# Two-layer graph network on one core: last h2 tile deferred, maxima moved, second rows through TensorE, fillers ahead of the first z

### What does this kernel compute?

```python
h = relu(layernorm(x))
# gat_layer, 8 heads of 768 features
h = (x @ W).reshape(n, H, C)
alpha_s, alpha_d = einsum('nhc,hc->nh', h, a_s), einsum('nhc,hc->nh', h, a_d)
e = leaky_relu(alpha_s[src] + alpha_d[dst], 0.2)
m = segment_max(e, dst)
e = exp(e - m[dst])
alpha = e / (segment_sum(e, dst)[dst] + 1e-16)
out = segment_sum(h[src] * alpha, dst) + b
# then elu, and the second layer's product with W2 (8 * 768 -> 768)
```

### Which lines change?

The last h2 tile of a unit is issued after the next unit's z tiles instead of at the unit's end (not over the seam between the two halves). The maxima for the unit after next move from the end of a unit to its step 6, and the spreading of the rows to step 7. The rows of unit 1 are turned by TensorE in unit 0's z, and unit 0's first terms read the rows in PSUM. TensorE gets 24 and 12 products whose results are not used ahead of the first z. Preparation of one w_low in unit 0 comes a step earlier, ahead of the zeroing of h2; one W2 preparation comes later; the last eight chunks of edges, instead of four, are multiplied bank by bank at the end of the counting; the initial semaphore settings of VectorE come first.

```diff
-        W2_AT = {0: 0, 1: 1, 9: 2, 10: 3, 11: 4, 12: 5}
+        W2_AT = {0: 0, 7: 1, 9: 2, 10: 3, 11: 4, 12: 5}
         P_AT = {2: 0, 3: 1, 4: 2, 5: 3, 8: 4, 9: 5, 10: 6, 11: 7}
-        USUAL = (W1_AT, W2_AT, P_AT, 12, 13)
-        FIRST = ({7: 2, 8: 3, 9: 4, 10: 5}, {7: 0, 8: 1, 9: 2, 10: 3, 11: 4, 12: 5},
-                 {6: 0, 7: 1, 8: 2, 9: 3, 10: 4, 11: 5, 12: 6, 13: 7}, 14, 15)
+        USUAL = (W1_AT, W2_AT, P_AT, 12, 13, 6, 7)
+        FIRST = ({6: 2, 8: 3, 9: 4, 10: 5}, {7: 0, 8: 1, 9: 2, 10: 3, 11: 4, 12: 5},
+                 {6: 0, 7: 1, 8: 2, 9: 3, 10: 4, 11: 5, 12: 6, 13: 7}, 14, 15, None, None)
+        SECOND = (W1_AT, W2_AT, {4: 0, 5: 1, 6: 2, 7: 3, 8: 4, 9: 5, 10: 6, 11: 7}, 12, 13, 13, 13)
...
@@ sp_pair
-                spread(sp, reg(sp, u + 1), (j + 1) % 2)
+                if isinstance(u, int) and u == 1:
+                    spread(sp, 2, 0)
...
+                    if t == spread_at:
+                        spread(sp, reg(sp, u + 2), j)
...
@@ exponent_terms (VectorE)
-            if first and s == 0:
-                dve.wait_ge(m_fkept, 1)
+            rows = [ab_rows[par][:, a, :] for a in range(2)]
+            second = isinstance(hv, int) and hv == 1
+            if first:
+                if s == 0:
+                    rows = [bank[1], bank[0]]
+                    dve.wait_ge(m_first, 1)
+                else:
+                    dve.wait_ge(m_fkept, 2)
+            elif second:
+                if s == 0:
+                    dve.wait_ge(m_fkept, 4)
...
@@ dve_pair
-                        for n in range(KT):
-                            dve.memset(ps[:, n, :], 0.0).then_inc(m_zero, 1)
...
+                    if first and t == KT:
+                        for n in range(KT):
+                            dve.wait_ge(m_zt, n + 1 + S)
+                            dve.memset(ps[:, n, :], 0.0).then_inc(m_zero, 1)
+                    if isinstance(u, int) and u == 1 and t == 1:
+                        maxima(dve, 2, 0)
-                    if t == last:
+                    if t == max_at:
                         maxima(dve, reg(dve, u0 + (j + 2)), j)
...
@@ first_scalar (ScalarE)
+            act.wait_ge(m_terms, 1 + S)
             for a in range(2):
-                act.wait_ge(m_first, a + 1)
                 act.activation(ab_rows[0][:, a, :], bank[1 - a], ACT.Copy).then_inc(m_fkept, 1)
...
+            for a in range(2):
+                act.wait_ge(m_first, a + 3)
+                act.activation(ab_rows[1][:, a, :], bank[1], ACT.Copy).then_inc(m_fkept, 1)
...
@@ count_products (TensorE)
-            steps = [(0, 1), *((j,) for j in range(2, CG - 4)), tuple(range(CG - 4, CG))]
+            last = 4 if g < NG - 1 else RING
+            steps = [(0, 1), *((j,) for j in range(2, CG - last)), tuple(range(CG - last, CG))]
...
+        def keep_warm(pe, products):
+            pe.wait_ge(s_low, NT * NG)
+            for n in range(products):
+                pe.matmul(ps[:, 5, :], xh[:, 0, 0:P], xh[:, n % NT, 0:512], start=True, stop=True)
...
@@ first_rows
+            pe.wait_ge(s_xhi, NT)
+            keep_warm(pe, 24)
             pe.wait_ge(m_ab, 1 + S)
             to_row(pe, bank[1], ab[0][:, 0, :])
             pe.wait_ge(s_lc, 3)
             to_row(pe, bank[0], ab[0][:, 1, :])
+            keep_warm(pe, 12)
...
@@ first_z
+            pe.wait_ge(m_ab, 2 + S)
+            to_row(pe, bank[1], ab[1][:, 0, :])
...
-                if k < DT:
+                if k == 0:
+                    pe.wait_ge(m_fkept, 3)
+                    to_row(pe, bank[1], ab[1][:, 1, :])
+                elif k <= DT:
...
@@ pe_pair
+                    pe.wait_ge(m_u, at(j, KT, 0))
                     pe.wait_ge(m_sumlow, at(j, 1, 1))
...
                     for k in range(KT):
                         z_tile(pe, at, j, k)
+                if not (j == 0 and opening):
+                    h2_tile(pe, at, j - 1, KT - 1)
                 h_tile(pe, at, j, 0, first)
                 h_tile(pe, at, j, 1, first)
                 for i in range(2, KT):
                     h_tile(pe, at, j, i)
-                    h2_tile(pe, at, j, i - 2, half)
-                h2_tile(pe, at, j, KT - 2, half)
-                h2_tile(pe, at, j, KT - 1, half)
+                    if i == 2 and j == 0 and opening:
+                        pe.wait_ge(m_zero, (half + 1) * 6 + S)
+                    h2_tile(pe, at, j, i - 2)
+                h2_tile(pe, at, j, KT - 2)
...
+                h2_tile(pe, counter(pe, half * H + H - 1), 0, KT - 1)
```

More of the change, by code:

```diff
@@ L294, in layer_one @@
         W1_AT = {0: 0, 1: 1, 7: 2, 8: 3, 9: 4, 10: 5}
-        W2_AT = {0: 0, 1: 1, 9: 2, 10: 3, 11: 4, 12: 5}
+        W2_AT = {0: 0, 7: 1, 9: 2, 10: 3, 11: 4, 12: 5}
         P_AT = {2: 0, 3: 1, 4: 2, 5: 3, 8: 4, 9: 5, 10: 6, 11: 7}
-        USUAL = (W1_AT, W2_AT, P_AT, 12, 13)
-        FIRST = ({7: 2, 8: 3, 9: 4, 10: 5}, {7: 0, 8: 1, 9: 2, 10: 3, 11: 4, 12: 5},
-                 {6: 0, 7: 1, 8: 2, 9: 3, 10: 4, 11: 5, 12: 6, 13: 7}, 14, 15)
+        USUAL = (W1_AT, W2_AT, P_AT, 12, 13, 6, 7)
+        FIRST = ({6: 2, 8: 3, 9: 4, 10: 5}, {7: 0, 8: 1, 9: 2, 10: 3, 11: 4, 12: 5},
+                 {6: 0, 7: 1, 8: 2, 9: 3, 10: 4, 11: 5, 12: 6, 13: 7}, 14, 15, None, None)
+        SECOND = (W1_AT, W2_AT, {4: 0, 5: 1, 6: 2, 7: 3, 8: 4, 9: 5, 10: 6, 11: 7}, 12, 13, 13, 13)
         def plan(u):
-            return FIRST if isinstance(u, int) and u == 0 else USUAL
+            if isinstance(u, int) and u < 2:
+                return (FIRST, SECOND)[u]
+            return USUAL
         def load_w1(sp, u, at, j, i):
@@ L323, in sp_pair @@
                 u = reg(sp, u0 + j)
-                w1_at, w2_at, p_at, sum_at, last = plan(u)
+                w1_at, w2_at, p_at, sum_at, last, max_at, spread_at = plan(u)
                 if isinstance(u, int) and u == 0:
@@ L357, in _ @@
             sp.dma_start(b1r, env["b1"].rearrange("(c p) -> c p", p=P)).then_inc(s_b1, 16)
-            for s in (m_abr[1], *m_w1, *m_w2, m_store, m_as):
+            for s in (*m_w1, *m_w2, m_store, m_as):
                 sp.sem_inc(s, S)
-            for s in (m_abs, m_abr[0]):
+            for s in m_abr:
                 sp.sem_inc(s, 16 + S)
-            sp.sem_inc(m_mask, 32 + S)
+            for s in (m_mask, m_abs):
+                sp.sem_inc(s, 32 + S)
             sp.wait_ge(s_v, 2 * KT * H)
@@ L594, in exponent_terms @@
                 dve.wait_ge(m_p, at(j, NT, s + 1 - ring))
-            dve.tensor_scalar(slot(ta, s, first), ab_rows[par][:, 0, :], lc[:, s, bass.ds(hv, 1)], 0.0, ALU.add, ALU.min)
+            dve.tensor_scalar(slot(ta, s, first), rows[0], lc[:, s, bass.ds(hv, 1)], 0.0, ALU.add, ALU.min)
             if s >= ring or not first:
@@ L599, in exponent_terms @@
                 dve.wait_ge(m_sum, at(j, NT - 1, 0 if s < 2 else max(1, s - 2)))
-            if first and s == 0:
-                dve.wait_ge(m_fkept, 2)
-            dve.tensor_scalar(slot(tb, s, first), ab_rows[par][:, 1, :], lc02[:, s, bass.ds(hv, 1)], 0.0, ALU.add,
+            elif s == 0:
+                dve.wait_ge(m_first, 2)
+            dve.tensor_scalar(slot(tb, s, first), rows[1], lc02[:, s, bass.ds(hv, 1)], 0.0, ALU.add,
                               ALU.min).then_inc(m_terms, 1)
@@ L779, in _ @@
         def _(dve):
-            count_edges(dve)
             for s in (m_top, m_small, m_ab, m_terms, m_expo, m_p, m_pl, m_deneps, m_rden, m_zt, m_zl, m_w1l,
@@ L786, in _ @@
             dve.sem_inc(m_sumlow, 1 + S)
+            count_edges(dve)
             first_weights(dve)
@@ L892, in count_scalar @@
             act.activation(b1c[:], ps[:, 6, P:P + H * KT], ACT.Copy).then_inc(s_lc, 1)
-            act.wait_ge(s_root, 1)
-            act.activation(stat[:, 4, :], stat[:, 4, :], ACT.Exp)
+            act.activation(rden[:, HALF - 1:HALF], ident[:, 0:1], ACT.Exp)
         def exponential(act, at, j, s, first=False):
@@ L1053, in count_products @@
         def count_products(pe, g):
-            steps = [(0, 1), *((j,) for j in range(2, CG - 4)), tuple(range(CG - 4, CG))]
+            last = 4 if g < NG - 1 else RING
+            steps = [(0, 1), *((j,) for j in range(2, CG - last)), tuple(range(CG - last, CG))]
             for step in steps:
-                hots_ready(pe, g * CG + step[-1])
                 for b in range(NT):
@@ L1065, in count_products @@
                         c = g * CG + j
+                        if b == 0:
+                            hots_ready(pe, c)
                         mm = pe.matmul(ps[:, b, :], src_hot[:, c % RING, b * P:(b + 1) * P],
@@ L1132, in first_z @@
                 mm.then_inc(m_z, 1)
-                if k < DT:
+                if k == 0:
+                    pe.wait_ge(m_fkept, 3)
+                    to_row(pe, bank[1], ab[1][:, 1, :])
+                elif k <= DT:
                     pe.wait_ge(s_near2, NT)
-                    if k >= 1:
-                        pe.wait_ge(s_mk2, k)
+                    if k == 1:
```

(17 more changed lines are left out.)

### What did one profiled run look like?

One profiled execution on the slowest core, in us unless ns is written; L12 is line 12 of the kernel. 1 busy time (PEld: TensorE's weight loads), 2 busy tenths in 40 slices (PEclk: granted clock), 3 DMA queues, 4 the chain that ended last, 5 costly groups with the idle time before them and its releaser, 6 DMA issues. The chain is left out here.

```text
span 1902.5 us, 25245 instructions
## 1 busy us (share of the span) xinstructions
PE 1764.5 (93%) x8688; PEld 1184.2 (62%) x8688; DVE 1470.5 (77%) x2532; ACT 766.8 (40%) x1174; POOL 74.2 (4%) x59
## 2 busy tenths in 40 slices
PE   7999978999999999999989999999999999186889
PEld 3444434757767576675848567685766758186449
DVE  8988678877877787787778778777877877879841
ACT  4676044433535344353434434353443535125120
POOL 0000000000000000000000000000000000622300
PEclk9999989999999999999999999999999999688899
DMA  7452022222332323322232332222233222310001
GB/s 260 135 156 72 26 67 83 67 94 72 98 103 59 90 62 97 98 75 94 66 112 67 95 90 81 102 59 90 64 95 95 85 95 64 133 34 1 30 29 67
DMA packets 131351, 159.86 MB, mean 84 GB/s; under 512 B 23144, under 2 KB 98712, under 8 KB 128416
## 3 DMA queue, kind: packets, MB, share of 16 engines
q1 hardware_dynamic: 130192, 155.21, 26.4%
q10 hardware_dynamic: 1040, 3.15, 0.4%
HBM read 151.41 MB, written 6.92 MB: 83 GB/s over the span
## 5 line engine op out<-in xcount | busy, mean ns | idle before, releaser
L1156 PE MATMUL ps<-p_high,xh 128*128 128x512 f16 x720 | 273.1, 379 | 4.8 <-DVE work L650 3.5
L1156 PE MATMUL ps<-p_low,xh 128*128 128x512 f16 x720 | 272.9, 379 | 3.0 <-issue 3.0
L1156 PE MATMUL ps<-p_high,xl 128*128 128x512 f16 x720 | 272.9, 379 | 0.0
L1176 PE MATMUL ps<-z_high,w_high 128*128 128x512 f32 x576 | 231.0, 401 | 20.9 <-DVE z_low L654 14.0
L1066 PE MATMUL ps<-dst_hot,src_hot 128*128 128x512 f16 x1024 | 222.9, 381 | 12.3 <-DVE dst_hot L499 12.3
L1176 PE MATMUL ps<-z_low,w_high 128*128 128x512 f32 x576 | 225.7, 392 | 0.0
L1176 PE MATMUL ps<-z_high,w_low 128*128 128x512 f32 x576 | 225.6, 392 | 0.0
L1066 PEld LDWEIGHTS ps<-dst_hot,src_hot 128*128 128x128 f16 x1024 | 100.3, 98 | 134.4 <-issue 14.0
L918 ACT ACTIVATE z_high<-work 128x512 fp32r<-128x512 f32 x96 | 60.4, 630 | 234.1 <-DVE work L650 234.1
L1191 PE MATMUL ps<-w_high,h_high 128*128 128x512 f32 (+1 forms) x768 | 149.2, 336 | 0.3 <-DVE w_low L663 0.3
L1191 PE MATMUL ps<-w_low,h_high 128*128 128x512 f32 (+1 forms) x768 | 149.4, 337 | 0.0
(11 more groups left out here) (232 smaller groups left out, 2997.0 us busy)
## 6 DMA issues: line engine op xcount, KB each, us to landing
w_raw<-in_L_gnn_W_dram SPq DMA_DIRECT2D x196, 384.0 KB, 3.5
wv<-in_L_gnn_W_dram SPq DMA_DIRECT2D x48, 384.0 KB, 3.5
mask_half<-mask_dram SPq DMA_DIRECT2D x16, 1024.0 KB, 8.2
as_row<-logit_rows SPq DMA_DIRECT2D x18, 512.0 KB, 6.1
ab_rows<-ab_dram SPq DMA_DIRECT2D x17, 512.0 KB, 4.9
arow<-in_L_gnn_a_src_dram SPq DMA_DIRECT2D x8, 384.0 KB, 4.6
arow<-in_L_gnn_a_dst_dram SPq DMA_DIRECT2D x8, 384.0 KB, 5.6
xt<-in_x_dram ACTq DMA_DIRECT2D x1, 3072.0 KB, 21.6
```

The costliest lines, as they stand in the source:

```text
L1156: mm = pe.matmul(bank[(k + 1) % 2], a[:, s, kk], b[j][:, s, :], start=(s == 0 and n == 0), stop=(s == NT - 1 and n == 2))
L1176: mm = pe.matmul(bank[(i + 1) % 2], a[:, i % 2, k, :], b[:, k, :], start=(k == 0 and n == 0), stop=(k == KT - 1 and n == 2))
```

### How long did it take before?

| what | value |
|---|---|
| median of 3 runs | 1906.89 us (1905.44 to 1907.26) |
| profiled execution | 1904.31 us, span 1902.5 us |
| TensorE busy | 1764.5 us, 93% of the span |
| VectorE busy | 1470.5 us, 77% |
| ScalarE busy | 766.8 us, 40% |
| granted TensorE clock, mean | 0.972 |

### What was expected?

TensorE was taken to bound the kernel, leaving its idle time and slow clock to win. Terms 9 + 2 + 5 + 4 = 20 us, less 2 us for new waits, gave 1889 us, range 1880 to 1898.

### What happened to the run time?

New time over old: 0.9891, so faster.

The changed kernel takes 1885.99 us (median of 4 runs, 1883.77 to 1887.73); the kernel before, measured beside it, 1907.08 us. The ratio is 0.9891 with a 95% interval of 0.9873 to 0.9908: 21 us, or 1.1%, faster. The profiled execution has a span of 1881.4 us against 1902.5 us, and TensorE is busy for 1767.6 us against 1764.5 us, with 52 products more (8740 against 8688): nearly the same work, less idle time.

The account below looks back on a forecast made before the run.

Parts of the forecast that it names:

- That TensorE bounds the kernel: Where the change acts, TensorE is busy for 93% of the span, so only idle time and slow clock can be won.
- Seams: Between a unit's last z and first h: 9 us from z_low waits covered by the deferred tile, 2 us from earlier rows.
- Unit 0: First unit: the 7.0 us w_low wait goes, about 3 us return as a new wait; 5 us gained with the clock.
- 2 us for new waits at unit ends: Taken off the 20 us sum; the sum's low part had only 0.4 us of slack before the denominator.
- Head: Before and in first z: fillers save 2.5 us, other edits about 4.5, row products and mask copies take back about 3.
- The warning: Unit ends: the 0.4 us slack missed by 1.5 us in 14 units, clock staying low, about 1912 us; slower 0.05.

### Why was the prediction right, and where a step was wrong?

**The main cause.** Most of the 21 us came from the steady loop, by two edits that gain only together: the last h2 tile deferred behind the next unit's z, and the maxima moved off the seam to the middle of a unit, with the rows spread from there. The loop from unit 1's to unit 15's denominator went from 1165.2 to 1146.6 us, and TensorE's idle time in it from 21.6 to 6.1 us. With the deferral alone the kernel was 1.71% slower than before and its loop took 1193.8 us; with the deferral taken out of the changed kernel, so that the moved maxima stayed, it was 0.55% slower than before and its loop took 1193.1 us. On that same chip, kernels with both had loops of 1149.5 and 1152.4 us.

What the maxima's move brings is early rows. In the kernel before, the maxima stand at a unit's end, the rows that follow from them reach VectorE late, and VectorE passes its wait on to TensorE. Here is one unit, first on VectorE, then on TensorE:

```profile
557.80 0.49 DVE L595 TENSOR_SCALAR ta<-ab_rows,lc 128x512 f32<-128x512 f32 x1 [4.41 <-DMA ab_rows<-ab_dram]
```

```profile
578.05 0.50 PE L1176 MATMUL ps<-z_high,w_high 128*128 128x512 f32 x1 [1.24 <-DVE z_low L654]
```

All eleven waits for z_low in that loop end 20.3 to 20.5 us after VectorE gets the rows (19.7 in unit 1). With the rows early, these waits were gone after unit 2 even in the kernel with the deferral taken out; and at the opening of the second half, where the changed kernel defers no tile, the 2.6 us of the kernel before went too (0.9 us for w_low came).

What the deferral brings is cover for the maxima's new place. There they take VectorE for 5.8 us just ahead of the h tiles; without the deferred tile's 4.2 us of products TensorE waited 20.0 us for w_low. That is less than half of the 43.6 us that separate this kernel's loop from the 1149.5 us above: TensorE also stood still for 12.0 us at the starts of loop passes, whose cause no run isolates, and ran for 23.9 us of the loop at half the clock instead of 3.4. The deferral needs the other edit in turn, as it pulls the denominator 4.2 us earlier while VectorE is still in the maxima and the rows are no earlier; alone, it made TensorE wait 45.5 us for rden and scaled z.

**That TensorE bounds the kernel and only its idle time and slow clock can be won: right.** Its busy time changed by 3 us (1764.5 to 1767.6), while the span fell by 21.1 us.

**Seams, 9 us for z_low waits covered by the deferred tile and 2 us for earlier rows: right in direction, too small, and the two causes weighed wrongly.** The waits for z_low fell from 14.0 to 1.6 us, but the loop gave 18.6 us. In the loop all 12.4 us of them went, also at the opening of the second half, which was to keep its own. The waits for scaled z, for rden and for nothing that the profile shows fell from 9.1 to 2.9 us, 3.2 us for w_low were new, and TensorE's busy time fell by 3.1 us. Those z_low waits were waits for late rows, passed on by VectorE; the prediction took the rows for a scattered 2 us and did not price the maxima's move, which is half of the pair.

**Unit 0, 5 us for a w_low made earlier: wrong.** Two parts of it held: with the earlier w_low put back, the 7.0 us wait returned and unit 1's denominator came 3.8 us later; and the first h2 tile did wait, 3.59 us, for the W2 low part. What the step left out is the deferral in unit 0 itself. There the weights for unit 1 end later than the last h tile, so the moved tile left a hole: TensorE waited 5.97 us for the low part of the sum, where it had waited 1.1 us. The "2 us for new waits at unit ends" looked for this loss in the loop, where the slack of some 0.4 us was in fact enough (0.9 us of waits at the denominator in 14 units); it came in unit 0, and three times as large. From the first h product to unit 1's denominator, counting the 4.2 us of the deferred tile that is still to do then, unit 0 lost 1.7 us. With the same head and the same earlier w_low but no deferral, measured on another chip, that stretch took 59.8 us with no tile left to do, against 62.4 in the kernel before and 59.9 with 4.2 us left in the changed one: the earlier w_low gained 2.6 us there, and the deferral took 4.3 back.

**Head, 4 us net: right in size, but not in its parts.** The first h product started 4.7 us earlier. Without the fillers, it came 4.1 us later in relation to the end of the counting, so they are worth about the whole of it when the clock holds, where 2.5 us was counted. The other edits gave about 2.5 us where 4.5 was counted: the counting ended 1.5 us earlier, and without the fillers the first z came 1.0 us sooner after it than in the kernel before. From the first z to the first h product the kernel without the fillers took 40.9 us against 38.9, so row products and mask copies took back about 2 us where 3 was counted; the row products added are 16, not eight. With all head and unit 0 edits but the old loop, the kernel gained 6.0 us (0.36%, interval 0.23% to 0.49%); on the same chip the whole change gained 29.0 us.

**The sum.** 1889 us was forecast and 1885.99 us measured. That is near partly by luck, as two errors met: the loop gave 7.6 us more than 9 + 2, and unit 0 gave 6.7 us less than 5.

**The warning.** The way to the other side was named as a denominator that comes before the low part of the weights' sum, by 1.5 us in each unit. It did not happen with both edits in. The deferral alone did make the kernel 1.71% slower, but by another way: there too TensorE waited for that low part only in unit 0 (6.0 us), and lost its time one step later, at rden and scaled z.

**What stays open.** The loop before differs between chips more than the loop after (the kernel before took 1907, 1917 and 1925 us on three chips, the changed one 1886 and 1896). VectorE's wait for the rows from 400 to 1600 us fits this: 46.3 us in the kernel before on the first chip, 63.8 us with the old loop on the third, 5.6 and 13.2 us in the changed kernel. With the old loop on the third chip the waits for z_low rose with it, to 23.2 us in the loop; behind waits of 2.1 to 3.9 us the granted clock fell to half there, for 23.9 us in all against 3.4 in the kernel before on the first chip, and TensorE was busy for 1153.5 us of the loop against 1143.6. Why the rows take longer on one chip than on another is not shown. In one seam of the kernel before, the queue of SyncE shows the path:

```profile
625.84 0.38 SPq L288 DMA_DIRECT2D ab_dram<-ab  x1
635.38 0.33 SPq L292 DMA_DIRECT2D ab_rows<-ab_dram  x1
```

The rows' load starts 9.5 us after their store and 4.2 us before VectorE uses the rows (639.60 us); in the changed kernel a unit's load starts 38 us ahead of that use. The rows follow from the maxima, and no run moved one without the other, so their shares in the 18.6 us are not separated.

### What carries over to other kernels?

When one engine's work is deferred to cover a wait, its partner's work is due earlier by the same amount: look for what the partner does in that stretch (here 5.8 us of maxima, and the rows that follow from them) and move both, or measure each alone first. Follow a wait back through the engine that ends it: the waits for z_low looked like VectorE's slowness and were waits for rows, 20 us earlier. A tile that looks movable may be covering a second wait at its old place; check every seam where the schedule differs, such as the first unit. Products that keep the clock up are worth what the slow clock costs in the stretch that follows, here 4.1 us.

### What did the runs show of the hardware that was not expected?

The granted clock after a gap is not the same from run to run. With the same fillers and the same gap of 2.42 us, the first z products took 0.38 us in one execution of the changed kernel, and 0.58 to 0.63 us for the first eight in another, where the first h product then came 52.4 us after the last transpose instead of 50.7. The granted clock of the first 3 us of z was 1.00 in the one and 0.50 in the other, that is, at the upper of its two levels (2.4 GHz) and at the lower (1.2 GHz). The Trainium skill, page "TensorE: Matmul & The Clock Gate", section "What's actually happening", says that the monitor's window runs freely and is not started by the kernel. The two traces are in line with that, as the kernel, the fillers and the gap are the same in both and the clock is not; no run here shows where the window stood.

Engines stood still without a semaphore where a loop pass follows another: VectorE for 2.9 us ahead of rden in five passes of the kernel before (2.9 to 3.2 us with the deferral alone), TensorE for 0.3 to 1.3 us at a time in three of them and for 1.5 to 3.3 us in the kernel with the deferral taken out. Each of these pauses ends 1.3 to 1.7 us after a transfer of instructions by DMA has landed. In the kernel with the deferral taken out, 1.5 MB of loads were in flight at one of these starts, but the two 16 KB transfers of instructions there took 0.9 and 1.1 us, as many do elsewhere. The Trainium skill, page "Runtime: NRT & Kernel Launch", section "Instruction fetch mechanics", says that a taken branch outside the fetched pages costs a fetch by DMA before execution goes on. The traces agree in the place and in the transfers that land just ahead; no run here changes the fetch alone.
